# Key and value products of the context made in plain float32 instead of three split passes

## What was changed

The context is no longer split: the tiles `ctx_hi` and `ctx_lo`, the copy on ACT and the subtraction on DVE that made them are gone. Each chunk of a context product is one plain float32 matmul of the loaded context and the loaded weight, instead of three matmuls of parts. The own rows' products keep their three passes, so the weight parts are still made, but the low part, which takes the place of the loaded weight, now waits until the context product of its pair is done. Then the orders of all five instruction streams are new.

```diff
-        ctx_hi = placed("ctx_hi", out_at + 2 * D * 4, [P, C, S], F32R)
-        ctxT, ctx_lo = placed("ctxT", ctx_at, [P, C, S]), placed("ctx_lo", ctx_at, [P, C, S], F32R)
+        ctxT = placed("ctxT", ctx_at, [P, C, S])
...
 def weights_low(eng, kind, j, c):
             wait(eng, lo_ok[kind][c], j)
+            if kind == "kv":
+                eng.wait_ge(kv_ps, made(0, j))
...
 keys_values(n, c):
                 if t:
+                    high, low = parts["kv"][i]
                     pe.wait_ge(xT_lo, c // 2 + 1)
+                    (the three matmuls of parts, as before, with xT)
                 else:
-                    pe.wait_ge(ctx_lo_ok, 1)
-                rows, low_rows = xT if t else (ctx_hi, ctx_lo)
-                high, low = parts["kv"][i]
-                pe.wait_ge(hi_ok["kv"][c], i + 1)
-                pe.matmul(kv_bank(n)[:], rows[:, c, :], high[:, c, :], start=c == 0, stop=False)
-                pe.matmul(kv_bank(n)[:], low_rows[:, c, :], high[:, c, :], start=False, stop=False)
-                pe.wait_ge(lo_ok["kv"][c], i + 1)
-                mm = pe.matmul(kv_bank(n)[:], rows[:, c, :], low[:, c, :], start=False, stop=c == C - 1)
+                    pe.wait_ge(ctx_in, 16)
+                    pe.wait_ge(raw_in["kv"][i], 16)
+                    mm = pe.matmul(kv_bank(n)[:], ctxT[:, c, :], raw["kv"][i][:, c, :], start=c == 0, stop=c == C - 1)
```

The loads, up to the first output weights:

```diff
 load_x()
 load_self_keys_values()
+load_self_queries(0)
 load_tables()
-load_self_queries(0)
+load_self_queries(1)
 load_keys_values(0)
 load_context()
-load_self_queries(1)
 load_keys_values(1)
+load_weights("wq", 0)
 load_keys_values(2)
 load_keys_values(3)
 load_self_output()
-load_weights("wq", 0)
 load_weights("wq", 1)
```

More of the change, by code:

```diff
@@ L399, in _ @@
             mask_made()
+            cleared()
             row_variance(0)
-            cleared()
             row_rstd(0)
             self_tables()
-            low("kv", 0, 3)
-            low("kv", 0, 1)
             self_probs(0)
             self_probs(1)
+            key_rms(0)
             self_probs(2)
-            key_rms(0)
-            low("kv", 1, 1)
             self_probs(3)
             self_probs(4)
+            key_rms(1)
             self_probs(5)
@@ L415, in _ @@
             self_probs(7)
-            key_rms(1)
             key_rms(2)
-            low("kv", 3, 1)
-            low("kv", 3, 3)
-            key_rms(3)
+            low("wq", 1, 1)
             row_variance(1)
             row_rstd(1)
+            key_rms(3)
             row_eps()
+            low("wq", 0, 0)
             key_rms(4)
             query_rms(0)
+            low("wq", 1, 0)
             key_rms(5)
-            low("wo", 0, 2)
-            low("wq", 2, 0)
+            low("wo", 0, 1)
             query_rms(1)
-            key_rms(6)
+            low("wq", 2, 2)
+            query_rms(2)
             low("wq", 3, 2)
-            low("wq", 3, 1)
-            query_rms(2)
             low("wq", 4, 1)
             query_rms(3)
-            low("wq", 4, 2)
+            key_rms(6)
+            low("wq", 4, 3)
+            low("wo", 0, 2)
             dequantised(0)
-            low("wo", 1, 3)
             query_rms(4)
[L440 to L444, removed]
+            low("kv", 3, 3)
+            low("wo", 2, 2)
+            low("wq", 5, 3)
+            low("wo", 2, 1)
             low("wq", 6, 3)
             query_rms(5)
[L447 to L450, removed]
+            low("wq", 6, 0)
+            key_rms(7)
+            dequantised(1)
+            low("wo", 3, 2)
             query_rms(6)
-            low("wo", 3, 1)
-            low("wq", 7, 0)
-            low("wo", 5, 3)
+            chunks_added(1)
+            low("wo", 4, 0)
+            low("wo", 4, 1)
             low("wo", 4, 2)
@@ L457, in _ @@
             query_rms(7)
-            low("wo", 5, 2)
+            low("wo", 5, 3)
+            low("wo", 5, 1)
             low("wo", 6, 0)
@@ L461, in _ @@
             low("wo", 6, 1)
-            low("wo", 7, 0)
+            low("wo", 7, 1)
             low("wo", 7, 3)
@@ L584, in _ @@
             exps(3)
-            self_queries_copied(1)
+            values_high(0)
             keys_squared(0)
+            high("wq", 0, 0)
+            high("wq", 0, 3)
+            exps(4)
+            keys_high(0)
+            self_probs_copied(1)
+            values_high(1)
+            keys_squared(1)
+            exps(5)
+            self_probs_copied(3)
+            exps(6)
+            exps(7)
+            keys_high(1)
+            self_probs_copied(5)
+            keys_squared(2)
             high("kv", 1, 1)
-            values_high(0)
+            values_high(2)
+            self_probs_copied(7)
+            self_output_copied(0)
+            high("kv", 2, 2)
             high("kv", 2, 0)
[L590 to L606, removed]
             self_output_copied(1)
[L608 to L611, removed]
+            high("wq", 1, 1)
             keys_high(2)
+            high("wq", 1, 2)
+            keys_squared(3)
             rows_high(0)
             rows_high(1)
-            keys_squared(3)
-            high("wq", 1, 1)
             values_high(3)
+            high("wq", 1, 0)
+            high("wq", 1, 3)
+            high("kv", 3, 0)
             keys_high(3)
-            high("wq", 1, 0)
-            high("wq", 2, 1)
[L621 to L626, removed]
+            high("wq", 2, 3)
+            values_high(4)
+            high("wq", 2, 2)
+            keys_squared(4)
+            high("wq", 2, 0)
+            queries_squared(0)
+            high("wq", 2, 1)
+            high("kv", 2, 1)
+            high("wo", 0, 0)
             keys_high(4)
+            high("wo", 0, 1)
             keys_squared(5)
@@ L630, in _ @@
             queries_high(0)
-            high("wo", 0, 1)
-            high("wo", 0, 0)
+            high("wo", 1, 1)
+            high("wo", 0, 2)
             queries_squared(1)
+            probs(0, 0)
+            high("wo", 0, 3)
+            probs(0, 1)
+            high("wq", 3, 3)
             high("wq", 3, 1)
[L635 to L640, removed]
             high("wq", 3, 2)
-            values_high(6)
+            queries_high(1)
@@ L643, in _ @@
+            high("wo", 1, 2)
             probs_high(0, 0)
-            queries_high(1)
             probs_high(0, 1)
             queries_squared(2)
-            high("wq", 4, 3)
[L648 to L654, removed]
+            high("wq", 3, 0)
+            high("wq", 4, 1)
+            keys_high(5)
+            keys_squared(6)
+            high("wq", 4, 0)
@@ L655, in _ @@
+            values_high(6)
+            high("wo", 1, 0)
+            probs(1, 0)
+            probs(1, 1)
+            queries_squared(3)
+            high("wq", 4, 2)
+            queries_high(2)
+            output_high(0)
+            probs_high(1, 0)
+            high("wq", 4, 3)
+            probs_high(1, 1)
+            high("wo", 2, 3)
+            high("wq", 5, 0)
             high("wq", 5, 1)
-            high("wq", 4, 2)
-            high("wo", 1, 2)
+            high("wo", 2, 2)
+            output_high(1)
@@ L658, in _ @@
+            probs(2, 0)
+            probs(2, 1)
             high("wq", 5, 2)
[L659 to L665, removed]
             queries_squared(4)
-            high("wo", 2, 0)
+            high("wq", 6, 2)
+            high("kv", 3, 3)
             probs_high(2, 0)
             probs_high(2, 1)
+            high("wo", 2, 0)
+            keys_high(6)
@@ L686, in _ @@
[L686 to L693, removed]
+            high("wo", 2, 1)
+            high("wo", 3, 3)
+            probs_high(3, 0)
+            high("wo", 3, 0)
+            high("wo", 3, 1)
+            high("wq", 7, 2)
+            probs_high(3, 1)
+            queries_squared(5)
+            high("wq", 6, 0)
@@ L694, in _ @@
+            high("wq", 7, 3)
+            high("wq", 7, 1)
             probs(4, 0)
             high("wq", 7, 0)
+            high("wo", 4, 0)
             probs(4, 1)
+            high("wo", 3, 2)
+            keys_squared(7)
+            values_high(7)
             probs_high(4, 0)
+            probs_high(4, 1)
             queries_high(5)
-            high("wq", 7, 3)
-            probs_high(4, 1)
+            output_high(3)
+            high("wo", 4, 3)
             queries_squared(6)
-            high("wo", 4, 3)
@@ L708, in _ @@
             keys_high(7)
+            probs_high(5, 0)
+            probs_high(5, 1)
             high("wo", 4, 1)
             high("wo", 5, 0)
[L711 to L714, removed]
             queries_squared(7)
+            high("wo", 5, 2)
             probs(6, 0)
             probs(6, 1)
+            high("wo", 5, 1)
+            high("wo", 5, 3)
             output_high(5)
-            high("wo", 5, 2)
-            high("wo", 6, 0)
             probs_high(6, 0)
             probs_high(6, 1)
+            high("wo", 6, 1)
             queries_high(7)
+            high("wo", 6, 0)
+            high("wo", 6, 3)
```

(248 more changed lines are left out.)

202 lines of the change are left out of this document (51 added, 151 removed).

## What the kernel has to compute

```python
x = x + attn(layernorm(x), Wq, Wk, Wv, Wo)                 # 32 heads of 16, 8 key/value heads, causal
x = x + xattn(layernorm(x), ctx, Wq, Wk, Wv, Wo, q_w, k_w)
x = x + layernorm(x) @ dequantised(q4, scale).T + bias

def xattn(latents, context, ...):                          # 32 heads of 128, 8 key/value heads
    kv = concatenate([context, latents], axis=1)           # 128 + 128 rows
    q, k, v = latents @ Wq, kv @ Wk, kv @ Wv               # Wq 512x4096, Wk and Wv 512x1024
    q, k = rms_norm(q, q_w), rms_norm(k, k_w)              # by head
    return softmax(q @ k.T / sqrt(128)) @ v @ Wo           # Wo 4096x512
```

## Where the time went without the edit

| What | Value |
|---|---|
| Time, median of 2 | 149.61 us (149.19 to 150.03) |
| Profiled execution: its own time | 149.63 us |
| Profiled execution: span of the slowest core | 147.8 us (all cores 145.7 to 147.8) |
| Granted TensorE clock | 1.0 of full speed (one core 0.999) |
| Busy, PE | 136.3 us (92%) |
| Busy, DVE | 126.5 us (86%) |
| Busy, ACT | 100.6 us (68%) |
| Busy, POOL | 86.9 us (59%) |
| Chain that ended last | PE 45%, DVE 25%, issue 8%, ACT 7%, DMA 6%, POOL 6% |

### One profiled run, no edit

The page is one execution under the profiler, slowest core; times in us unless marked ns, Lnnn a source line. Parts: engine busy times, 40 slices in busy tenths (PEclk is TensorE's granted clock), DMA queues, the critical chain, the costliest instruction groups (busy, mean ns, idle before and its releaser), DMA issues.

```text
span 147.8 us, 2752 instructions; the slowest of 8 cores (145.7 to 147.8 us)
## 1 busy us (share of the span) xinstructions
PE 136.3 (92%) x761; PEld 108.4 (73%) x761; DVE 126.5 (86%) x253; ACT 100.6 (68%) x347; POOL 86.9 (59%) x99
## 2 busy tenths in 40 slices
PE   5857889999999898999999999999999999999992
PEld 5845556565786666887688888877778888878991
DVE  0435999998897779999999998989999999899962
ACT  3100998998825957898886698999774969567220
POOL 7400639975264256939539569679659289833330
DMA  3999999999600459950997780016007070750002
GB/s 112 215 295 326 345 339 317 324 328 277 266 0 0 136 205 286 291 226 0 315 295 268 271 277 0 2 18 266 0 13 275 0 275 9 151 213 0 0 0 71
DMA packets 4622, 25.89 MB, mean 175 GB/s; under 512 B 640, under 2 KB 896, under 8 KB 1920
## 3 DMA queue, kind: packets, MB, share of 16 engines
q1 hardware_dynamic: 4608, 25.73, 53.8%
HBM read 25.46 MB, written 0.26 MB: 174 GB/s over the span
## 4 chain that ended last, share of the span: by engine, by line
PE 45%; DVE 25%; issue 8%; ACT 7%; DMA 6%; POOL 6%; SPq 1%; DVEq 0%; ACTq 0%; POOLq 0%
DMA a_wq<-in_a_wq 6%; DVE wq_lo L225 4%; PE ps_y L1359 3%; PE ps_y L1362 3%; PE ps_y L1360 3%; DVE a_max L789 3%; ACT wq_hi L546 2%; PE ps_q L1281 2%; POOL wq_lo L225 2%; DVE kv_lo L225 2%; PE ps_q L1284 2%; PE ps_q L1282 2%; POOL q_rms L342 2%; DVE pT_lo L852 2%; PE ps_kv L1259 2%
## 5 line engine op out<-in xcount | busy, mean ns | idle before, releaser
L225 POOL TENSOR_TENSOR wo_lo<-raw_wo,wo_hi 128x512 fp32r<-128x512 f32 x15 | 20.7, 1390 | 11.6 <-ACT wo_hi L546 5.3
L524 ACT ACTIVATE p<-ps_s,neg_max 128x256 f32<-128x256 f32 x32 | 14.9, 478 | 7.5 <-DVE neg_max L839 7.5
L546 ACT ACTIVATE wq_hi<-raw_wq 128x512 fp32r<-128x512 f32 x28 | 17.5, 659 | 0.0
L225 DVE TENSOR_TENSOR wq_lo<-raw_wq,wq_hi 128x512 fp32r<-128x512 f32 x24 | 16.5, 708 | 0.7 <-ACT wq_hi L546 0.7
L1281 PE MATMUL ps_q<-wq_hi,xT_hi 128*128 128x512 f32 x32 | 13.8, 430 | 0.8 <-DVE kT_lo L822 0.4
L546 ACT ACTIVATE wo_hi<-raw_wo 128x512 fp32r<-128x512 f32 x22 | 13.5, 656 | 0.0
L1284 PE MATMUL ps_q<-wq_lo,xT_hi 128*128 128x512 f32 x32 | 12.7, 397 | 0.0
L847 DVE TENSOR_TENSOR p<-p,inv 128x512 f32<-128x512 f32 x16 | 12.2, 760 | 0.6
L1282 PE MATMUL ps_q<-wq_hi,xT_lo 128*128 128x512 f32 x32 | 12.5, 391 | 0.0
L1359 PE MATMUL ps_y<-wo_hi,oT_hi 128*128 128x512 f32 x28 | 12.2, 434 | 0.0
L225 DVE TENSOR_TENSOR wo_lo<-raw_wo,wo_hi 128x512 fp32r<-128x512 f32 x17 | 12.0, 721 | 0.0
(11 more groups left out here) (255 smaller groups left out, 453.6 us busy)
## 6 DMA issues: line engine op xcount, KB each, us to landing
raw_wq<-in_x_wq SPq DMA_DIRECT2D x8, 1024.0 KB, 7.2
raw_wo<-in_x_wo SPq DMA_DIRECT2D x8, 1024.0 KB, 5.9
raw_kv<-in_x_wkv SPq DMA_DIRECT2D x4, 1024.0 KB, 15.0
a_wq<-in_a_wq SPq DMA_DIRECT2D x2, 512.0 KB, 10.9
a_wo<-in_a_wo SPq DMA_DIRECT2D x1, 1024.0 KB, 20.9
a_wkv<-in_a_wkv SPq DMA_DIRECT2D x1, 512.0 KB, 5.6
raw_kv<-in_q SPq DMA_DIRECT2D x1, 512.0 KB, 3.5
raw_kv<-in_q_scale SPq DMA_DIRECT2D x1, 512.0 KB, 4.5
```

The costliest lines, as they stand in the source:

```text
L225: eng.tensor_tensor(low[:, c, :], raw[kind][j % SETS[kind]][:, c, :], f32(high[:, c, :]), ALU.subtract).then_inc(lo_ok[kind][c], 1)
L524: e = act.activation(p[:, g, :], ps_s[h][:, g % 2 * KV:(g % 2 + 1) * KV], ACT.Exp, bias=neg_max[:, j, g:g + 1], accum_out=total[:, j, g:g ...
L546: weights_high(act, lambda out, src: act.activation(out, src, ACT.Copy), kind, j, c)
```

## On the chip

New time over old: 1.1028, so slower.

The kernel after took 165.07 us (median of 11 executions, 164.51 to 165.62). Beside it the kernel before took 150.2 us (median of 10, 149.13 to 163.29). The ratio is 1.1028 with a 95% interval of 1.0985 to 1.1072: slower, by about 15 us.

The account below looks back on a forecast made before the run. The prediction took TensorE to bound the kernel from about 20 us on, with DVE and ACT nearly as busy. Its terms, 2.7 - 2.2 - 1.3 = -0.8 us, took 149.6 to about 148.8 us, range 145.8 to 152.0.

Parts of the forecast that it names:

- TensorE bounds the kernel from about 20 us on, so its own work counts nearly in full.: From 20 to 30 us TensorE is busy 9.64 of 10 us; waits can be won back only where it stands still.
- Sixteen plain chunks add 16 x 0.17 = 2.7 us.: Context products: a plain float32 chunk takes 0.86 us against about 0.69 for three passes, adding 2.7 us over sixteen chunks.
- Loading the query weights earlier wins 2.2 us: the first context product starts near 17.3 us.: At the start: earlier query weights and no context parts move the first context product from 19.47 us, minus 2.2 us.
- Another 1.3 us of short later waits are won back.: TensorE's later waits: DVE eased where it is full and context products needing no parts, estimated at minus 1.3 us.
- The rival named in the prediction: Stretch to 50 us: later weight parts, ACT, DVE and loads undo the early gain, about 152.3 us; no own chance given.

## Review

### Why the prediction was wrong

The prediction was 148.8 us, within 2%, with a range up to 152.0; measured were 165.07 us.

**The main cause is TensorE's clock, and it is the new start that takes it down, not the plain products.** In the kernel after the granted clock fell from 1.0 to 0.81 at 11 to 13 us and stayed there; cores with the fall spanned 162.7 us, cores of the same kernel without it 148.3 us, so the clock is worth 14.4 us of the loss. It falls for pairs of neighbouring cores together; a pair is called fallen here when its mean clock is under 0.95, and in the kernel after 35 of 52 pairs were. The kernel before with only the new start (query weights loaded first, the two query products close behind the key and value product, context still in three passes) took 164.45 us, with 14 of 16 pairs fallen, and in its trace they fell before the first context product. By estimate about 3 us of its loss are not of the fall but of a pause of 2.5 to 4.2 us for the context's low part, which the kernel after doesn't have: its fallen cores spanned 162.2 us, those of the kernel before 159.1. The kernel after with only its start put back kept the clock in 26 of 28 pairs and took 154.95 us. The kernel before with only plain context products kept it in 19 of 24 pairs, and the kernel before as it was in 66 of 72.

No single move of the start does it alone. With only the five loads put back in the kernel after, 9 of 20 pairs fell; with only its second query product moved later, 13 of 24; with both, and the first mask matmuls put back too, 2 of 28. That it is the closed pauses of TensorE, and not another feature of the new start, is argued from the traces and fits most pairs but not all: in the kernel before, cores 2 and 3 were busy for 3.00 and 2.79 of the 3 us from 8 to 11 us and kept their clock.

The level is told by the Trainium skill, "TensorE: Matmul & The Clock Gate", Part 1: a peak-current limit takes a whole die to 13/16 of the clock once a third core of it starts dense matmuls, and holds it while the load lasts. The level (0.81) agrees with the trace, and so does the holding: every core of the profiled execution stood at 0.81 from 13 us to its end. The rest differs, and the measurement decides: here pairs of cores fell and not dies (in one execution of the kernel after, six cores stayed at 1.0 for 147 to 150 us beside two at about 0.826), and the kernel before, with TensorE busy for 92% of the span of its slowest core, kept 1.0 on 66 of 72 pairs. That it is a current limit is argued from that page; the runs show which part of the kernel brings it on.

Step by step:

- *TensorE bounds the kernel from about 20 us on, so its own work counts nearly in full.* Too strong at 1.0: the chain that ended last was TensorE for only 45%, and 2.7 us of added work cost about 2. At 0.81 it became true: 86%. An estimate from these figures says why a clock 19% lower cost only 10%: 45% of the chain takes 1/0.81 times as long, which is 0.45 x 23% = 10%.
- *Sixteen plain chunks add 16 x 0.17 = 2.7 us.* The mechanism was right and the size a little high. With the plain products alone in the kernel before, where no core's clock fell, the kernel was about 1.9 us slower (ratio 1.0125, interval 1.0041 to 1.0209, two executions).
- *Loading the query weights earlier wins 2.2 us: the first context product starts near 17.3 us.* It did start earlier, at 16.68 us even at the lower clock (15.17 to 16.68 us over the cores, before 17.50 to 19.47). **This is the step that failed, and it was the largest gain in the sum**: the same move closed the pauses of TensorE between 8 and 12 us on nearly all cores at once, and the clock went with them. The pauses were taken for pure loss, and the clock of 1.0 for given: its fall, put at nothing, cost 14.4 us.
- *Another 1.3 us of short later waits are won back.* They were lost instead. With its start put back, cores of the kernel after at full clock spanned 149.9 us (median), 3.2 us more than the 146.7 of the kernel before beside them. The plain products alone made 2.1 us (148.6 against 146.5), so about 1.1 us is left for the new later orders. With the new start, the cores that kept their clock spanned 148.3 us, about 1.6 us less than with the old one, so the early start did leave a gain there. Both are estimates, differences of medians of separate runs. Together with the plain products they leave 1.8 us more than before (148.3 against 146.5): had no clock fallen, the time would by this estimate have been near 149.6 + 1.8 = 151.4 us, inside the range but a loss.

Where the later orders lose can be read from the kernel after with its tables loaded first, on core 0, which kept the clock. The first context product started at 15.66 us (core 0 of the kernel before: 17.89), the first own rows' product at 44.20 us (before: 44.10): by then the dearer products had used up the early start. Windows of that core (columns as in the windows of all engines above):

```profile
40.00:60.00 20.00, 17.45 (x84) 13.18 (x83) 17.84 (x33) 14.35 (x51) 12.96 (x17) 1.00 0.64 228
60.00:80.00 20.00, 17.13 (x92) 13.68 (x91) 18.98 (x35) 18.52 (x60) 9.84 (x12) 1.00 0.42 154
```

and of the kernel before (core 5, its slowest; core 0 has 18.54 and 19.42 us of TensorE):

```profile
40.00:60.00 20.00, 18.54 (x89) 14.30 (x88) 17.23 (x37) 11.95 (x43) 11.13 (x16) 1.00 0.41 136
60.00:80.00 20.00, 19.46 (x109) 16.11 (x108) 19.28 (x38) 18.30 (x65) 12.80 (x14) 1.00 0.71 232
```

TensorE does 3.4 us less from 40 to 80 us. DVE's timeline of core 0 shows what stands in this stretch now:

```profile
45.13 1.55 DVE L225 TENSOR_TENSOR kv_lo<-raw_kv,kv_hi 128x512 fp32r<-128x512 f32 x1
...
48.19 1.90 DVE L225 TENSOR_TENSOR kv_lo<-raw_kv,kv_hi 128x512 fp32r<-128x512 f32 x3
```

Between 40 and 60 us DVE makes six low parts of the key and value weights (`kv_lo`, 5.3 us), where in the kernel before it made none there on any core. They were not spared but put off, into a stretch in which TensorE needs DVE for the query rows: over the span its query products waited 2.4 us for them (`q_raw`), before 0.4 us. With the start put back all eight cores show the same, with 5.3 to 6.2 us of these pieces behind 40 us and 1.6 to 2.4 us of such waits, so it comes from the later orders and not from the start or the clock. That the waits come from the pieces put off is read from the traces and was not tried by itself.

The rival named in the prediction (the early gain not kept, because the weight parts start later and the other engines pace the kernel, 152.3 us) came nearer: parts made later do hold TensorE up. It was still 13 us away, since it too took the clock for given. No term of the sum asked what a fuller TensorE does to its clock, though the change's visible effect at the start was to fill it.

### What to carry to other kernels

Read the granted clock of each core before any other line, and time a denser schedule on all the cores that will run: here closing pauses of about 1 us at the start brought the first context product of the slowest core forward by 2.8 us (19.47 to 16.68) and cost 14.4 us. When the loss is in the clock, find the moment of the fall and look at what ran before it, since what runs only after it (here the plain products, the change's headline) can't have brought it down; they cost about 2 us, by their own length. And where a value is still needed later, not needing it early only moves the work; ask which stretch it moves into.

### What the hardware showed unexpectedly

- The granted clock falls to 0.81 for pairs of cores (0 and 1, 2 and 3, 4 and 5, 6 and 7), in some executions one pair, in others all four. In every profiled execution with fallen pairs it then stayed down; only a pause could change it further: in the kernel before with the new start, core 3 went from 0.81 to 0.50 behind a pause of 3.47 us, and then back to 0.81, not to 1.0.
- The fall comes late: with the second query product moved away, it came at 12 to 13 us on a core that was standing still, behind 4 us of nearly unbroken matmuls.
- A pause on one core of a pair is no sure guard. In the trace of the kernel after with the tables first, core 0 was busy for 8.96 of the 9 us from 8 to 17 us and kept 1.0, beside core 1, which had waited 1.32 us for its query weights. But core 5 had waited 1.25 us in the same trace, beside core 4, which was busy without a break from 8 to 13 us, and that pair fell at 14 us. What decides for one pair stays open.
- A pause can also be too long: after a wait of 3.40 us core 0 of the kernel with the five loads put back ran at 0.50 until about 21 us and then at 1.0. The same page and part of the Trainium skill gives half the clock as the state of an idle engine, and this trace agrees. The kernel before has several short pauses instead, 0.7 to 1.4 us each on its core 5, and mostly escapes both penalties; a single pause of that length, as with the tables first, did not keep the clock up in 16 of 20 pairs.
